# Four evacuation banks in the stages with 24 attention steps, one pair of score banks there, and a reordered agenda

**Profiler page.** How to read it: one execution, slowest core, us unless ns; L and a number is a source line. 1 busy time by engine, 2 the same in 40 slices (tenths; PEclk the granted TensorE clock), 3 DMA queues, 4 the chain that set the end, 5 groups by cost and what they waited for, 6 DMA issues and landing times.

```text
span 2979.9 us, 44801 instructions; the slowest of 8 cores (2963.8 to 2979.9 us)
## 1 busy us (share of the span) xinstructions
PE 2513.3 (84%) x14768; PEld 1028.7 (35%) x14768; DVE 1211.1 (41%) x1798; ACT 1350.5 (45%) x1883; POOL 608.7 (20%) x1001
## 2 busy tenths in 40 slices
PE   1477888887788898877888877878999999999997
PEld 0222333232232223333333333333444444444443
DVE  4775574666775623354434444421012012012112
ACT  2145667673456667644544445464221231231230
POOL 5011111001110102344444344454000000000000
PEclk9678999998899999887888888887999999999999
DMA  5311233333434331232222222163612112112011
GB/s 146 95 53 69 79 111 106 130 112 122 148 105 132 108 103 57 84 107 75 96 82 71 89 80 69 58 193 95 232 54 79 38 53 85 32 54 85 18 53 50
DMA packets 121135, 268.89 MB, mean 90 GB/s; under 512 B 21504, under 2 KB 26624, under 8 KB 120912
## 3 DMA queue, kind: packets, MB, share of 16 engines
q1 hardware_dynamic: 105472, 214.10, 22.1%
q0 software_dynamic: 14384, 47.72, 5.4%
q10 hardware_dynamic: 1056, 4.19, 0.4%
HBM read 191.52 MB, written 78.64 MB: 91 GB/s over the span
## 4 chain that ended last, share of the span: by engine, by line
PE 67%; DVE 11%; issue 9%; ACT 7%; DMA 4%; POOL 1%; DVEq 0%; ACTq 0%; SPq 0%; POOLq 0%
PE ps L853 15%; PE ps L840 15%; PE ps L680 8%; PE ps L798 6%; PE ps L625 6%; PE ps L781 6%; PE ps L808 4%; ACT arena L872 2%; DMA arena<-x 2%; PE ps L649 2%; ACT arena L882 2%; DVE arena L1141 1%; DMA arena<-W_fc 1%; PE ps L727 1%; ACT arena L885 1%
## 5 line engine op out<-in xcount | busy, mean ns | idle before, releaser
L872 ACT ACTIVATE arena<-ps 128x1024 bf16<-128x1024 f32 (+2 forms) x768 | 738.0, 974 | 631.5 <-PE ps L781 629.6
L1322 POOL TENSOR_SCALAR_AFFINE_SELECT arena<-arena 128x256 bf16<-128x256 bf16 x512 | 238.5, 474 | 1369.6 <-ACT arena L872 1368.6
L853 PE MATMUL ps<-arena 128*128 128x512 bf16 x2048 | 443.3, 379 | 0.0
L840 PE MATMUL ps<-arena 128*128 128x512 bf16 x2048 | 443.3, 379 | 0.0
L680 PE MATMUL ps<-arena 128*128 128x512 bf16 x1024 | 337.1, 445 | 30.1 <-DVE arena L1183 10.4
L781 PE MATMUL ps<-arena 64*128 64x512 bf16 (+2 forms) x1984 | 309.0, 346 | 51.2 <-ACT arena L872 49.0
L798 PE MATMUL ps<-arena 128*64 128x512 bf16 (+2 forms) x1984 | 323.3, 362 | 19.4 <-DVE arena L1118 17.6
L1296 DVE SCALAR_TENSOR_TENSOR arena<-ps,arena 128x512 f32<-128x512 f32 x64 | 44.2, 691 | 717.2 <-PE ps L853 717.2
L625 PE MATMUL ps<-arena 128*128 128x512 bf16 x1024 | 309.8, 415 | 24.3 <-DVE arena L1203 10.2
L808 PE MATMUL ps<-arena 128*64 128x512 bf16 (+3 forms) x1664 | 307.8, 379 | 0.0
L1000 ACT ACTIVATE arena<-ps,arena 128x512 bf16<-128x512 f32 x256 | 175.1, 687 | 249.1 <-PE ps L840 249.0
(11 more groups left out here) (119 smaller groups left out, 2357.5 us busy)
## 6 DMA issues: line engine op xcount, KB each, us to landing
arena<-W_fc SPq DMA_DIRECT2D x64, 512.0 KB, 3.6
arena<-W_proj SPq DMA_DIRECT2D x64, 512.0 KB, 4.8
arena<-x SPq DMA_DIRECT2D x32, 512.0 KB, 4.0
wqT<-arena SPq DMA_DIRECT2D x64, 256.0 KB, 2.1
arena<-x POOLq DMA_DIRECT2D x32, 512.0 KB, 4.9
out<-arena POOLq DMA_DIRECT2D x32, 512.0 KB, 5.6
arena<-xnT SPq DMA_DIRECT2D x15, 1024.0 KB, 5.3
xnd<-arena SPq DMA_DIRECT2D x32, 256.0 KB, 2.1
```

Of the source, the lines that this page charges most:

```text
L840: i = t.matmul(bank(fk % 4), wfcT[:, fk, k, :], fx[sp % 2][:, :, k, :], start=(k == 0), stop=(k == 7))
L853: i = t.matmul(bank(4 + n % 4), h2[:, fk, 128 * tci:128 * (tci + 1)], wpjT[:, 4 * half:4 * half + 4, fk // 8, fk % 8, :], start=(fk == 0), ...
L872: s_.activation(ptb[n % N_PT][:, :, q0:q1], ps[:, 1024 * (n % 2):1024 * (n % 2 + 1)].rearrange("p (h q) -> p h q", h=2)[:, :, q0:q1], AF.E ...
L1322: i = p.affine_select(out=ap, in_=ap, pattern=[[0, 2], [1, 128]], compare_op=ALU.is_ge, fill=0.0, base=0, channel_multiplier=-1)
```

**Old kernel.**

| | before |
|---|---|
| median of 3 runs | 2982.37 us |
| the profiled execution, its own time | 2981.48 us |
| its span on the slowest core (core 3) | 2979.9 us |
| spans of the eight cores | 2963.8 to 2979.9 us |
| granted clock of core 3, mean | 0.908 |
| TensorE busy | 2513.3 us (84%) |
| VectorE, ScalarE, GpSimd busy | 1211.1, 1350.5, 608.7 us |
| share of TensorE in the chain that ended last | 67% |
| share of VectorE, of ScalarE in it | 11%, 7% |

**Computes.**

```python
xn = layernorm(x)
s  = xn + global_latent_attn(rmsnorm(xn, n1w), ...)   # q, k, v, rope, qk_norm, causal softmax, wo
s  = s  + local_gqa_attn(rmsnorm(s, n2w), ...)        # the same, each row sees 256 keys
def qat_lora_linear(x, W, b, A, B):
    Wq = W + (clip(round(W / scale), -128, 127) * scale - W)   # scale = max|W| / 127
    return x @ Wq.T + b + 2 * (x @ A.T) @ B.T
g  = silu(qat_lora_linear(gelu(qat_lora_linear(xn, W_fc, ...)), W_proj, ...))
out = x + s * g
```

**Change tried.** In the stages of `FOUR` (-1, 0, 4 and 8 to 16) pieces take whichever of the banks 6, 7, 2, 3 was used longest ago, each with its own counter, and all scores go to banks 0 and 1. In every stage the emptying of a bank now comes first among the items of a tick, ahead of `mul`, `ln` and `ex`; `mul` moves one tick later, and in stages of pace 3 a pair's first product is at least 5 ticks, not 4, behind the last one of the pair before. The buffer of rounded weights is doubled, and its loads and roundings are issued two or three ticks earlier.

```diff
-        _t = max(_t, V_TICK[-1] + (4 if _s[4] else 0))
+        _t = max(_t, V_TICK[-1] + ((5 if PACE[_s[0]] == 3 else 4) if _s[4] else 0))
...
+FOUR = (-1, 0, 4) + tuple(range(8, 17))
...
-        SLOT[pc] = len(SLOT)
-        ORDER.append(pc)
+        _bank = min((6, 7, 2, 3) if _c in FOUR else (6, 7), key=lambda b: LATEST[b][1] if b in LATEST else -1)
+        _before = LATEST[_bank][0] if _bank in LATEST else None
+        SLOT[pc] = (_bank, SLOT[_before][1] + 1 if _before else 0)
+        LATEST[_bank] = (pc, len(SLOT))
...
-            early = V_TICK[N0[_c] - 1 if _c < 16 else N_STEPS - 1] + 4
+            early = V_TICK[N0[_c] - 1 if _c < 16 else N_STEPS - 1] + 5
...
-        if SLOT[pc] >= 2:
-
-            early = max(early, DONE[ORDER[SLOT[pc] - 2]] + 1)
+        if _before:
+
+            early = max(early, DONE[_before] + 1)
...
+def score_pair(n):
+
+    return n % 2 if STEP[n][0] not in FOUR else 0
...
-    at("DVE", _t + 2, "mul", _P)
+    at("DVE", _t + 3, "mul", _P)
...
-    at("SP", _t - 8, "q_load", _i)
-    at("ACT", _t - 4, "q_round", _i)
-    at("POOL", _t - 3, "q_int", _i, 0)
-    at("POOL", _t - 2, "q_int", _i, 1)
+    at("SP", max(_t - 11, DONE[("lt", 4)] + 2), "q_load", _i)
+    at("ACT", _t - 6, "q_round", _i)
+    at("POOL", _t - 5, "q_int", _i, 0)
+    at("POOL", _t - 4, "q_int", _i, 1)
...
-URGENT = {"mul": 0, "ln": 0, "ex": 0, "mask": 0, "ln_a": 1.5}
+URGENT = {"mul": 1, "ln": 1, "ex": 1, "mask": 1, "ln_a": 2}
...
-    return sorted(AGENDA[engine].get(tick, []), key=lambda it: URGENT.get(it[0], 1 if it in SLOT else 2))
+    return sorted(AGENDA[engine].get(tick, []), key=lambda it: URGENT.get(it[0], 0 if it in SLOT else 3))
...
-    qw_i = take(1024)
+    qw_i = [take(1024) for _ in range(2)]
...
-            if n >= 2:
-                t.wait_ge(exp_set, n - 1)
+
+            before = n - 1 if score_pair(n) == score_pair(max(n - 1, 0)) else n - 2
+            if before >= 0:
+                t.wait_ge(exp_set, before + 1)
```

More of the change, by code:

```diff
@@ L178, in pieces @@
     return out
+FOUR = (-1, 0, 4) + tuple(range(8, 17))
 SLOT, FIRST, DONE = {}, {}, {}
-FILL, ORDER = {}, []
+FILL, LATEST = {}, {}
+AFTER_STEPS, AFTER_PIECES = {}, {}
 EMIT = {}
@@ L193 @@
     for pc, ks in _costs:
-        SLOT[pc] = len(SLOT)
-        ORDER.append(pc)
+        _bank = min((6, 7, 2, 3) if _c in FOUR else (6, 7), key=lambda b: LATEST[b][1] if b in LATEST else -1)
+        _before = LATEST[_bank][0] if _bank in LATEST else None
+        SLOT[pc] = (_bank, SLOT[_before][1] + 1 if _before else 0)
+        LATEST[_bank] = (pc, len(SLOT))
+        if _bank < 4 and _c > 0 and _c - 1 not in FOUR and (_c, _bank) not in AFTER_STEPS.values():
+            AFTER_STEPS[pc] = (_c, _bank)
         early = T0[_c]
@@ L231, with fsem @@
         DONE[pc] = _tick
+    if _c in FOUR and _c + 1 not in FOUR and _c < 16:
+        AFTER_PIECES[N0[_c + 1] + 1 - N0[_c + 1] % 2] = [LATEST[b][0] for b in (2, 3)]
 def fbank(pc):
-    return 6 + SLOT[pc] % 2
+    return SLOT[pc][0]
+def fsem(pc):
+    return (6, 7, 2, 3).index(SLOT[pc][0])
 def fcount(pc):
-    return SLOT[pc] // 2
+    return SLOT[pc][1]
+def score_pair(n):
+    return n % 2 if STEP[n][0] not in FOUR else 0
 AGENDA = {e: {} for e in ("DVE", "ACT", "POOL", "SP")}
@@ L454, in build_program @@
     qwi = [take(2048, F32) for _ in range(2)]
-    qw_i = take(1024)
-    assert top[0] <= r_end
+    qw_i = [take(1024) for _ in range(2)]
+    assert top[0] <= r_end - 2048
     top[0] = r_end
@@ L518, in build_program @@
     xn_set, rms_ss, r1_set, xn_st = sem("xn_set"), sem("rms_ss"), sem("r1_set"), sems("xn_st", 2)
-    fl_ps, fl_ev = sems("fl_ps", 2), sems("fl_ev", 2)
+    fl_ps, fl_ev = sems("fl_ps", 4), sems("fl_ev", 4)
     xnf_in, ss_set, rs_set, nrm_set, trn_set, rope_set = (
@@ L588, in free @@
             if fcount(pc) > 0:
-                t.wait_ge(fl_ev[SLOT[pc] % 2], fcount(pc))
+                t.wait_ge(fl_ev[fsem(pc)], fcount(pc))
+            if pc in AFTER_STEPS:
+                t.wait_ge(exp_set, N0[AFTER_STEPS[pc][0]])
         def full(pc, i):
-            i.then_inc(fl_ps[SLOT[pc] % 2], 1)
+            i.then_inc(fl_ps[fsem(pc)], 1)
         def input_in(u):
             if u == 0:
-                for k in (2, 3):
+                for k in range(4):
                     pc = ("xt", 0, k)
-                    t.wait_ge(fl_ev[SLOT[pc] % 2], fcount(pc) + 1)
+                    t.wait_ge(fl_ev[fsem(pc)], fcount(pc) + 1)
             else:
@@ L637, in keyval @@
                 for lc in range(2):
-                    t.wait_ge(fl_ev[SLOT[("lat", u, lc)] % 2], fcount(("lat", u, lc)) + 1)
+                    t.wait_ge(fl_ev[fsem(("lat", u, lc))], fcount(("lat", u, lc)) + 1)
                 for j, w in enumerate((kup, vup)):
@@ L726, in correct @@
                 k = 4 * half + j
-                t.matmul(b[:, 128 * j:128 * (j + 1)], qw_i[:, 128 * k:128 * (k + 1)], id_bf, start=(j == 0), stop=False)
+                t.matmul(b[:, 128 * j:128 * (j + 1)], qw_i[i % 2][:, 128 * k:128 * (k + 1)], id_bf, start=(j == 0), stop=False)
                 yield
@@ L753, in turn_rows @@
                 src = s1b[tile(pc[1], pc[2])[0] % 2]
-                t.wait_ge(fl_ev[SLOT[o] % 2], fcount(o) + 1)
+                t.wait_ge(fl_ev[fsem(o)], fcount(o) + 1)
             free(pc)
@@ L773, in scores @@
             if n == N0[u]:
-                for pc in (("qt", u, 3), ("kt", u, 3), ("kv", u, 3)):
-                    t.wait_ge(fl_ev[SLOT[pc] % 2], fcount(pc) + 1)
-            if n >= 2:
-                t.wait_ge(exp_set, n - 1)
+                last = {}
+                for pc in [(kind, u, tci) for tci in range(4) for kind in ("kv", "qt", "kt")]:
+                    last[fsem(pc)] = max(last.get(fsem(pc), 0), fcount(pc) + 1)
+                for b in last:
+                    t.wait_ge(fl_ev[b], last[b])
+            before = n - 1 if score_pair(n) == score_pair(max(n - 1, 0)) else n - 2
+            if before >= 0:
+                t.wait_ge(exp_set, before + 1)
+            for pc in AFTER_PIECES.get(n, []):
+                t.wait_ge(fl_ev[fsem(pc)], fcount(pc) + 1)
             for kc, s0, s1, q0 in parts:
                 for h in range(2):
-                    i = t.matmul(bank(2 * (n % 2) + h)[:, s0:s1],
+                    i = t.matmul(bank(2 * score_pair(n) + h)[:, s0:s1],
                                  k1f[u // 4 % 2][64 * h:64 * h + 64, p // 4, 128 * kc:128 * (kc + 1)],
@@ L836, in pe_program @@
                     t.wait_ge(mul_set, N_PAIR)
+                    for b in LATEST:
+                        t.wait_ge(fl_ev[fsem(LATEST[b][0])], fcount(LATEST[b][0]) + 1)
                 if n >= 4:
@@ L868, in exponent @@
             q0, q1 = width(n)
+            j = score_pair(n)
             s_.wait_ge(qk_ps, n + 1)
@@ L872, in exponent @@
             s_.activation(ptb[n % N_PT][:, :, q0:q1],
-                          ps[:, 1024 * (n % 2):1024 * (n % 2 + 1)].rearrange("p (h q) -> p h q", h=2)[:, :, q0:q1],
+                          ps[:, 1024 * j:1024 * (j + 1)].rearrange("p (h q) -> p h q", h=2)[:, :, q0:q1],
                           AF.Exp, scale=0.125).then_inc(exp_set, 1)
@@ L888, in item @@
                 pc = ("lat", u, lc)
-                b = SLOT[pc] % 2
+                b = fsem(pc)
                 s_.wait_ge(fl_ps[b], fcount(pc) + 1)
@@ L893, in item @@
                     last = ("kv", u - 1, 3)
-                    s_.wait_ge(fl_ps[SLOT[last] % 2], fcount(last) + 1)
+                    s_.wait_ge(fl_ps[fsem(last)], fcount(last) + 1)
                 s_.activation(latf[:, lc, :], bank(fbank(pc)), AF.Copy).then_inc(fl_ev[b], 1)
@@ L1116, in item @@
                     old = ("o", u - 2, 3, 1)
-                    v.wait_ge(fl_ps[SLOT[old] % 2], fcount(old) + 1)
+                    v.wait_ge(fl_ps[fsem(old)], fcount(old) + 1)
                 v.tensor_tensor(attn_m[u % 2][:, pr, :], bank(4), rec, ALU.mult).then_inc(mul_set, 1)
@@ L1138, in item @@
                 kv = ("kv",) + arg
-                v.wait_ge(fl_ev[SLOT[kv] % 2], fcount(kv) + 1)
+                v.wait_ge(fl_ev[fsem(kv)], fcount(kv) + 1)
                 squares_free(ss_set, n + 1)
@@ L1330, in item @@
                 p.wait_ge(qy_set, i + 1)
-                if i > 0:
-                    old = ("cor", i - 1, half)
-                    p.wait_ge(fl_ps[SLOT[old] % 2], fcount(old) + 1)
+                if i > 1:
+                    old = ("cor", i - 2, half)
+                    p.wait_ge(fl_ps[fsem(old)], fcount(old) + 1)
                 cols = slice(512 * half, 512 * (half + 1))
-                p.tensor_scalar(qw_i[:, cols], qwi[i % 2][:, cols], MAGIC, None, ALU.subtract).then_inc(qi_set, 1)
+                p.tensor_scalar(qw_i[i % 2][:, cols], qwi[i % 2][:, cols], MAGIC, None, ALU.subtract).then_inc(qi_set, 1)
             elif kind == "wo1":
@@ L1441, in item @@
                     last = ("kv", u - 2, 3)
-                    q.wait_ge(fl_ps[SLOT[last] % 2], fcount(last) + 1)
```

(7 more changed lines are left out.)

**Forecast.** The prediction took TensorE, unsaturated through short waits for spare banks, to bound the local stages. Its sum was 2982 - 55 (bank waits) - 10 (stages 0 and 4) - 20 (clock) + 8 (exp) + 7 (mul) = 2912 us, range 2860 to 2968.

**Outcome.** The edit saved 5.5% of the run time.

The changed kernel takes 2817.96 us (median of four runs, 2816.25 to 2823.56), against 2981.51 us (four runs) before. The ratio is 0.9453, with a 95% interval of 0.9435 to 0.9472: 163.6 us less.

What follows compares the result with a forecast made beforehand.

Steps and rivals of the forecast that it cites:

- The stretch and the bound: Local stages, roughly 1335 to 2010 us: TensorE bounds them but is not saturated, 82 of 100 us busy at clock 0.85.
- I take 55 of the 79.5 us as removed: Local stages: TensorE's waits of rounding pieces (28.2 and 22.9 us), turns (18.0) and output projection (10.4); 55 us go.
- The clock, 20 us: Local stages: a fuller TensorE gets more clock, 0.85 halfway to 0.93, some 5% on about 550 busy us; 20 us counted.
- Stages 0 and 4, 10 us: Stages 0 and 4 have the same shape as the local stages and gain 10 us.
- Scores behind the previous exp, 8 us lost: Scores wait for the previous exp, not the last but one; ScalarE's standing behind VectorE partly reaches TensorE, costing 8 us.
- The strongest case against: Closed loop of scores, exp and next scores, plus late mul, gives back 77 + 48 us against 85 gained: about 3022 us.
- The later mul, 7 us lost: Global stages, gap not widened: mul comes a tick later, behind the emptyings; TensorE already waits 15.0 us; may cost 7 us.

**Why the prediction was wrong.**

The forecast was 2912 us, between 2860 and 2968; the kernel took 2818 us. The direction and the main mechanism held, and the gain was 163.6 us where 70 were forecast. The main cause of the gain is that with four PSUM banks for the pieces (the projections, turns and roundings between attention steps) TensorE hardly waits any more for VectorE or ScalarE to empty one of two, in the local stages (8 to 15, three ticks a step). That part alone brought 80 us (ratio 0.9725), and taking it out of the changed kernel cost about 95. The second buffer of rounded weights, issued earlier, is worth 37 us on top of the banks, the later tick of mul (VectorE's closing product of a pair of heads) with the wider gap behind it 32 us. Each microsecond of wait removed went with 1.7 us of length.

What failed are sizes, and one sign. Of the 94 us by which the forecast was too high, 35 are the clock, put at 20 us and measured at 55; 28 are the waits of the local stages, put at 55 less 8 us and measured at 75; and 27 are the stages of one tick a step, put at 7 us lost and measured at 20 gained.

- **The stretch and the bound: right.** 131 of the 163 us came from the local stages, where TensorE had been 80% busy at a clock of 0.84.
- **"I take 55 of the 79.5 us as removed": right for these four waits, too small for the stretch.** As means of the cores, the four waits for a bank that the forecast named fell from 79.0 to 20.2 us, 59 us; one of them, of the output projection for a bank that a query turn fills, grew from 8.1 to 17.7 us. Left out were the waits for a bank in smaller rows, some 37 us before and under 5 after, and the wait of rounding pieces for GpSimd, 17.5 us before and 4.4 after. That last one would have taken most of the place of the bank waits: with the banks changed alone it is 63 us, and the second buffer ends it. The sum had no term for that buffer. New and longer waits, for exp and for mul, take some 30 us of it, and all waits of TensorE in these stages together fell from 164.2 to 88.8 us, 75 us net.
- **The clock, 20 us: the term that failed most.** The forecast took half the way from 0.85 to 0.93 on 550 us of busy time, and then discounted it, since loads and short matmuls might not follow. Over the eight stages the clock went from 0.840 to 0.908, most of the way, and they hold 640 us of busy time; that fell by 55 us with the same matmuls. The discount for loads and short matmuls had no row behind it: busy time times mean clock was 639.5 × 0.840 = 537 before and 584.1 × 0.908 = 530 after, so busy time follows the clock almost in full. In the clock records of the traces TensorE is busy at half the clock for 205 us before and 105 after, which gives an estimate of 50 for these 55 us. The table shows the size of it over all eight kernels (local stages, mean of the cores):

| kernel | waits, us | length, us | mean clock |
|---|---|---|---|
| one pair of score banks alone | 164.7 | 804.2 | 0.839 |
| before | 164.2 | 803.4 | 0.840 |
| two banks, rest changed | 140.7 | 761.7 | 0.866 |
| four banks alone | 122.7 | 733.8 | 0.873 |
| one rounding buffer, rest changed | 112.2 | 705.8 | 0.893 |
| old order, rest changed | 101.4 | 689.8 | 0.911 |
| tick of mul as before, rest changed | 100.1 | 691.4 | 0.908 |
| the changed kernel | 88.8 | 672.3 | 0.908 |

  From first to last the waits fall by 75 us and the stretch by 131: 1.74 us for each us of wait, and the kernels between lie within 8 us of that line. This is a relation over eight kernels; besides it, 41 of the 42 falls of the clock on core 3 before came while TensorE idled or right behind an idle time. No run held the waits and moved the clock alone, so that short waits lower the clock is well supported and not shown in isolation. By the Trainium skill, page "TensorE: Matmul & The Clock Gate", section "A second HAM failure mode: psum-queue depth-cycling", another kernel that cycled through PSUM banks idled briefly between its groups of matmuls so often that its clock swung between the two levels, and throughput suffered from the swings; the trace agrees, with 42 falls before and 25 after, and 55 us of busy time beside 75 us of waits.
- **Stages 0 and 4, 10 us: right.** They are 9.7 us shorter (medians of the cores), though not evenly: some 8 us in stage 0 and under 2 in stage 4.
- **Scores behind the previous exp, 8 us lost: real, but not by itself.** With one pair of score banks and nothing else changed the kernel took as long as before (ratio 1.0001, 0.999 to 1.0012). Beside the other changes 14.8 us of waits of scores for exp appear in the local stages, more than forecast; they are in the net 75. The strongest case against put this loop at 77 us and had it beat the whole gain; that did not happen. The forecast had also taken a step as about 3 us, from a short stretch; over the local stages before it is 4.2 us (803 us for 192 steps), which leaves the loop more room.
- **The later mul, 7 us lost: wrong in sign.** The forecast read the 15.0 us for which TensorE waits for mul as a sign that mul must not be later. TensorE does wait longer for it now, 33.5 us, but not because mul is later: with mul at its old tick and all else changed it waits 38.4 us, and with the later mul, the wider gap and two banks 15.4 us, as before. And with mul back at its old tick, and the gap between pairs as before, the kernel was 32 us slower. The row to read was probably VectorE's: it stood 168.7 us at mul behind ScalarE's `ex` (the reciprocal that mul needs) in the local stages, 86.2 us with the change, and what stands behind mul in its queue are full banks. That this is the reason is argued: putting the emptyings first within a tick, with mul at its old one, cut the same wait from 148 to 113 us and brought only 3 us. The six stages of one tick a step, where I had put the loss, became 19.5 us shorter, and but for stage 7, where the rounding begins, only the order is changed in them. Which of the later tick and the wider gap does it in the local stages, the runs do not tell; where the step is one tick the gap was not widened, and those stages were still 11.5 us shorter than with mul at its old tick.

With the terms at their measured size the sum is 2982 - 75 - 55 - 10 - 20 = 2822 us, against 2818. The agreement is no proof of the terms, for the first two are the two halves, idle and busy, of what the local stages lost.

The parts do not add up by what each shows in the profile before. From 2981 us, four banks brought 80, the second rounding buffer then 50 (to 2853), the order (the later mul, the wider gap and the emptyings first) then 35. In the other sequence, banks 80, the order 47 (to 2855), the buffer 37. The order alone and the buffer alone were not run; together, with two banks, they brought some 69 us.

**What to carry to other kernels.**

Where one shared resource holds up many small pieces, list every other thing that a piece waits for, even if its row is short: behind the first wait stands the second, and a change that removes both is worth far more than the longer row (here 80 us with the banks alone, some 130 with the second buffer). Where the granted clock is well under 1 in a stretch full of short waits, price a microsecond of wait at more than one; dividing busy time times clock by the clock that a fuller stretch shows gives the size (here 639.5 × 0.840 / 0.93 = 578 us, against 584 measured). And before moving an operation in an engine's queue, read how long that engine itself stands at it, not only who waits for its result: a wait for it can grow (15.6 to 33.5 us here) merely because another wait in front of it is gone.

By the Trainium skill, page "Perfetto Trace Analysis", section "Optimizing Tensor Performance", independent groups of matmuls should rotate through different PSUM banks so that the emptying of one overlaps the next group. The runs agree: two banks for the pieces were already such a rotation, and four in place of two, with the scores of those stages kept to one pair of banks to make room and nothing else changed, took the kernel from 2981 to 2903 us.

**What the runs showed of the hardware.**

After an idle time of 3.08 us TensorE's granted clock lay at 0.50 for one window of 4 us and at 0.72 over the next, with TensorE fully busy in the latter. In the local stages of one core before, the clock fell to 0.50 42 times, and at 41 of the falls TensorE was idle or had just been idle for 0.7 us or more; after, it fell 25 times. A matmul of the output projection, always 128x512, took between 379 and 634 ns. Over the eight local stages, 75 us less of waiting went with 55 us less of busy time for the same matmuls.
